# The final sums of a mixture-of-experts kernel: read array by array, and shared by VectorE and GpSimd

## The edit

SyncE waits for each array's scatters by themselves, and loads all eight batches of `acc[0]`, then of `acc[1]`, then of `acc[2]`. Before the first load it waits for TensorE's last tile, since the loads overwrite weights. The first two arrays are added batch by batch as soon as both have come: batches 0 to 3 on VectorE, 4 to 7 on GpSimd. The rest of a batch (third array, gate, residual) is done by VectorE for batches 0 to 5 and by GpSimd for 6 and 7. The stores go out in the order 0, 1, 2, 6, 3, 4, 5, 7. The third loads use one semaphore for each batch.

```diff
+        TAIL_POOL = [6, 7]
+        TAIL_DVE = [b for b in range(NB) if b not in TAIL_POOL]
+        TAIL_STORES = [0, 1, 2, 6, 3, 4, 5, 7]
...
+        def tail_two(eng, b):
+
+            eng.wait_ge(ld_two[b // 2], 64)
+            return eng.tensor_tensor(ACCR[:, b, 0, :], ACCR[:, b, 0, :], ACCR[:, b, 1, :], ALU.add)
+
+        def tail_rest(eng, st, b):
+
+            a0 = ACCR[:, b, 0, :]
+            third, loads = ld_third[b]
+            eng.wait_ge(third, 16 * (loads + 1))
+            st(eng, eng.tensor_tensor(a0, a0, ACCR[:, b, 2, :], ALU.add))
+            v = a0.rearrange("p (t d) -> p t d", t=TT)
+            st(eng, eng.tensor_tensor(v, v, spread(GBALL[:, b:b + 1, :], 1, TT), ALU.mult))
+            return eng.tensor_tensor(xboth(b), xboth(b), v, ALU.add)
...
+            sp.wait_ge(s["down_used"], G0 + NSH + NT)
             for h in range(SUMS):
                 sp.wait_ge(added[h], 16 * len(range(h, NT, SUMS)))
-            for b in range(NB):
-                for h in range(SUMS):
+                for b in range(NB):
                     sp.dma_start(ACCR[:, b, h, :].rearrange("p (t d) -> p t d", t=TT),
-                                 acc[h][b * T:(b + 1) * T, :].rearrange("(n p) d -> p n d", p=P)).then_inc(ld_acc[b // 2], 16)
-            for b in range(NB):
-                sp.wait_ge(s["tail_dve"], b + 1)
+                                 acc[h][b * T:(b + 1) * T, :].rearrange("(n p) d -> p n d", p=P))\
+                        .then_inc(ld_two[b // 2] if h + 1 < SUMS else ld_third[b][0], 16)
+            for b in TAIL_STORES:
+                if b in TAIL_POOL:
+                    sp.wait_ge(s["tail_pool"], TAIL_POOL.index(b) + 1)
+                else:
+                    sp.wait_ge(s["tail_dve"], TAIL_DVE.index(b) + 1)
                 sp.dma_start(out[b * T:(b + 1) * T, :].rearrange("(n p) d -> p n d", p=P), xboth(b)).then_inc(out_stored, 16)
...
+            for b in range(NB // 2, NB):
+                tail_two(po, b).then_inc(s["tail_two"], 1)
+            po.wait_ge(s["tail_two"], NB // 2)
+            po.wait_ge(gates_stored, 16 * (2 + NB))
+            for b in TAIL_POOL:
+                tail_rest(po, order, b).then_inc(s["tail_pool"], 1)
...
+            for b in range(NB // 2):
+                order(dve, tail_two(dve, b))
             dve.wait_ge(gates_stored, 16 * (2 + NB))
-            for b in range(NB):
-                a0 = ACCR[:, b, 0, :]
-                dve.wait_ge(ld_acc[b // 2], 32 * SUMS)
-                for h in range(1, SUMS):
-                    order(dve, dve.tensor_tensor(a0, a0, ACCR[:, b, h, :], ALU.add))
-                v = a0.rearrange("p (t d) -> p t d", t=TT)
-                order(dve, dve.tensor_tensor(v, v, spread(GBALL[:, b:b + 1, :], 1, TT), ALU.mult))
-                dve.tensor_tensor(xboth(b), xboth(b), v, ALU.add).then_inc(s["tail_dve"], 1)
+            for b in TAIL_DVE:
+                if b >= NB // 2:
+                    dve.wait_ge(s["tail_two"], b - NB // 2 + 1)
+                tail_rest(dve, order, b).then_inc(s["tail_dve"], 1)
```

More of the change, by code:

```diff
@@ L408, in adaln_two_layers @@
         ld_tile = [sem(f"ld_tile{i}") for i in range(4)]
-        ld_acc = [sem(f"ld_acc{i}") for i in range(NB // 2)]
+        ld_two = [sem(f"ld_two_sums{i}") for i in range(NB // 2)]
         sh_stored = [sem(f"shared_stored{i}") for i in range(2)]
@@ L442, in adaln_two_layers @@
             "lg_ps", "lmax", "lexp", "row_ps", "row_done", "row_set", "selected", "rank_ps", "placed",
-            "tail_dve")}
+            "tail_two", "tail_dve", "tail_pool")}
         rows_in = [sem(f"rows_in{c}") for c in range(2)]
@@ L506, in adaln_two_layers @@
         LAST_USED = 15
+        TAIL_POOL = [6, 7]
+        TAIL_DVE = [b for b in range(NB) if b not in TAIL_POOL]
+        TAIL_STORES = [0, 1, 2, 6, 3, 4, 5, 7]
+        ld_third = [(ld_tile[i], len(range(i, NTT + NT, 4))) for i in range(4)]
+        ld_third += [(kept[i], NB // 2) for i in range(2)] + [(sh_stored[i], NTT // 2) for i in range(2)]
+        def tail_two(eng, b):
[9 more added lines that the diff above has]
+            return eng.tensor_tensor(xboth(b), xboth(b), v, ALU.add)
         block = ctx.enter_context(nc.Block())
```

## The computation

```python
    x = x + ga * _L1_attn_ref(h, ...)
    h = _layernorm(x, axis=-1) * (1 + cb) + sb
    x = x + gb * _L1_ffn_ref(h, ...)

    def _L1_ffn_ref(...):            # x: 2048 tokens x 256
        scores = softmax(x @ gate_w.T)
        topk_w, topk_ids = top_k(scores, 6)      # then made to sum to 1
        out = sum over experts e:  combine[:, e] * swiglu(x, w13[e], w2[e])
        return out + swiglu(x, sw13, sw2)
```

## The kernel as it stood

| | before |
|---|---|
| median of three runs, us | 1019.76 (1018.54 to 1025.74) |
| the profiled execution's own time, us | 1019.37 |
| its span in the profile, us | 1017.6 |
| busy: TensorE / VectorE / ScalarE / GpSimd | 85% / 69% / 47% / 44% |
| the last scatter's start, us from the span's start | 981.01 |
| VectorE's last operation starts, us | 1014.32 |

### Profiler output for the unedited kernel

How to read it: one execution, slowest core, us unless ns; L and a number is a source line. 1 busy time by engine, 2 the same in 40 slices (tenths; PEclk the granted TensorE clock), 3 DMA queues, 4 the chain that set the end, 5 groups by cost and what they waited for, 6 DMA issues and landing times. The chain is left out here.

```text
span 1017.6 us, 20846 instructions
## 1 busy us (share of the span) xinstructions
PE 865.8 (85%) x6418; PEld 695.8 (68%) x6418; DVE 704.6 (69%) x2203; ACT 476.1 (47%) x1259; POOL 446.6 (44%) x478
## 2 busy tenths in 40 slices
PE   0687879999999999999998978976789999999940
PEld 0333665766767768667676677876778999999940
DVE  0574573675866957958778576679777787777838
ACT  0223316334354273353443633654566667666730
POOL 0142105042244462553443545445046777777740
PEclk9975998989989899999999999998999999999975
DMA  9893390741911101110111022853466888888767
GB/s 356 301 342 91 125 304 8 252 139 52 310 42 41 37 29 36 59 36 29 37 41 38 23 70 76 275 187 111 145 145 116 146 143 145 142 146 136 136 126 257
DMA packets 72792, 133.03 MB, mean 131 GB/s; under 512 B 8144, under 2 KB 63056, under 8 KB 71264
## 3 DMA queue, kind: packets, MB, share of 16 engines
q1 hardware_dynamic: 45296, 57.39, 18.5%
q0 software_dynamic: 20592, 28.72, 15.7%
q10 hardware_dynamic: 6800, 45.60, 13.2%
HBM read 96.13 MB, written 77.51 MB: 171 GB/s over the span
## 5 line engine op out<-in xcount | busy, mean ns | idle before, releaser
L794 POOL DMA_INDIRECT ffn_sums<-tile_y,tile_index x111 | 171.9, 1549 | 97.1 <-DVE tile_index L1598 37.9
L2065 PE MATMUL psum<-moe_weights,hT_ffn_high 128*128 (+1 forms) x572 | 130.1, 350 | 18.8 <-DVE hT_ffn_low L1603 18.7
L1283 DVE TENSOR_REDUCE minus_max<-psum 128x2 f32<-128x512 f32 (+1 forms) x192 | 119.1, 683 | 14.0 <-PE psum L1906 7.1
L711 POOL DMA_INDIRECT expert_rows<-token_rows,places x96 | 98.3, 1024 | 52.2 <-DVE places L1479 26.7
L680 POOL TENSOR_TENSOR hid_low<-hid,hid_high 128x256 fp32r<-128x256 f32 x64 | 47.4, 740 | 143.3 <-ACT hid_high L847 143.2
L2065 PEld LDWEIGHTS psum<-moe_weights,hT_ffn_high 128*128 128x128 f32 x572 | 91.4, 194 | 22.5 <-issue 20.5
L1354 DVE COPY ctx_raw<-psum 128x256 f32<-128x256 f32 x64 | 27.1, 424 | 80.6 <-PE psum L1961 80.1
L1603 DVE TENSOR_TENSOR hT_ffn_low<-psum,hT_ffn_high 128x256 fp32r<-128x256 f32 x127 | 53.9, 424 | 33.3 <-ACT hT_ffn_high L1055 32.8
L1901 PE MATMUL psum<-mask_bf,ident_bf 128*128 128x256 bf16 (+1 forms) x192 | 49.2, 326 | 28.5 <-DVE minus_max L1283 19.1
L2065 PE MATMUL psum<-moe_weights,hT_ffn_low 128*128 (+1 forms) x286 | 70.9, 330 | 0.0
L1018 ACT ACTIVATE hid<-psum 128x176 f32<-128x176 f32 x143 | 45.2, 316 | 47.2 <-PE psum L2065 45.2
(11 more groups left out here) (279 smaller groups left out, 2487.0 us busy)
## 6 DMA issues: line engine op xcount, KB each, us to landing
expert_rows<-in_padrows ACTq DMA_DIRECT2D x8, 4608.0 KB, 24.9
tile_rows<-expert_rows SPq DMA_DIRECT2D x111, 144.0 KB
moe_raw<-in_moe SPq DMA_DIRECT2D x6, 1216.0 KB, 7.7
acc_rows<-ffn_sums SPq DMA_DIRECT2D x24, 256.0 KB, 6.3
ffn_sums<-in_padrows ACTq DMA_DIRECT2D x2, 2048.0 KB, 36.0
setup_area<-in_wmod SPq DMA_DIRECT2D x2, 1536.0 KB, 12.8
w_raw<-in_w SPq DMA_DIRECT2D x1, 2048.0 KB, 21.8
setup_area<-in_wo SPq DMA_DIRECT2D x1, 2048.0 KB, 9.2
```

Of the source, the lines that this page charges most:

```text
L711: po.indirect_dma_start(xs[:, :], bass.IndirectOffsetOnAxis(ap=IDX[par][:, tt, k:k + 1], axis=0), HR[:, par, tt, :], None).then_inc(sent[p ...
L794: po.indirect_dma_start(acc[i % SUMS][:, :], bass.IndirectOffsetOnAxis(ap=IX[:, i:i + 1], axis=0), YS[:, i % 4, :], None, compute_op=ALU.a ...
L1283: dve.tensor_reduce(to, B_MAX[gg].rearrange("p (r t) -> p r t", r=REP if u == 0 else 2), AX.X, ALU.max, negate=True).then_inc(s["max_done" ...
L2065: ins = mm(out, x(k, xs_), w(k, ws), start=(n == 0), stop=(n == 5), skip_group_check=True)
```

## A guess before measuring

The kernel's end was taken to be bound by the last scatter, then loads, then VectorE's serial sums; earlier loads and sums shared with GpSimd save 6.5 us at most, 6 taken, giving 1013.5 us, range 1009 to 1018.

## Measured

Change in run time: +0.43%.

The changed kernel takes 1027.56 us (median of 20 executions, 1021.36 to 1031.04), the kernel before 1022.85 us in 20 executions beside it (1017.72 to 1027.43): a ratio of 1.0043, with a 95% interval from 1.0024 to 1.0062. It is slower by 4 to 5 us. The execution that was profiled took 1023.56 us, with a span of 1021.8 us.

The account below looks back on a forecast made before the run.

Parts of the forecast that it names:

- a gain of 6 us: At the kernel's end: the path ends 6.5 us earlier at most, of which 6 is taken, since stores run closer behind loads.
- 18 operations of 0.70 us: VectorE's last part: from 996, six batches of three operations, 12.6 us in all, to about 1008.5.
- the two engines take longer beside each other: Final sums: adding on the same memory doubles each operation; GpSimd's ten sums end at 1019, the kernel at about 1024 us.
- the sum: Kernel's end: loads from 981.1, third arrays from 996, VectorE done about 1008.5, GpSimd 1008; 6.5 us earlier at most.
- GpSimd's size: Final sums: a GpSimd sum of 512 elements takes some 1.26 us, between 0.92 for 352 and 1.47 for 608.
- The start of the loads: After the first array's last scatter: loads start at about 981.1 instead of 984.78, 3.7 us earlier.
- The third arrays: Final loads: 6.3 MB at 353 GB/s takes 18 us; first two arrays in at 995, third ones from 996 to 1001.
- GpSimd's forecast end at 1008: Final sums: GpSimd adds four pairs from 993.5 to 999, then two batches of three operations from 1000.3, to 1008.
- within 1%: Whole kernel: the time changes by no more than 1% either way, chance 0.85; the forecast was a 0.6% gain.

## Review

### Why the prediction was wrong

It forecast a gain of 6 us, with 1013.5 us; the kernel lost 4 to 5 us.

**The main cause: VectorE's operations were not 0.70 us long.** The prediction counted 18 operations of 0.70 us, 12.6 us, for VectorE's last part (third array, gate and residual of six batches), and put the case that the two engines take longer beside each other last, as its way to be wrong. That is the step that failed. In the change eight of these 18 take 1.63 to 1.75 us, all of them beside an addition or a product on GpSimd, and the part takes 20.2 us. With GpSimd's ten operations left out, and loads and VectorE's work unchanged, it takes 12.4 us, and the kernel goes from a ratio of 1.0043 to 0.9957 of the kernel before. That is the whole loss and more. The durations that the sum used were of VectorE beside an idle GpSimd.

The trace of the kernel before held a warning, far from its end. There an operation of VectorE on two operands in SBUF (the on-chip memory that holds the tiles), 64x256, took 4.51 us beside a long one of GpSimd:

```profile
48.12 4.49 POOL L685 TENSOR_TENSOR w_hadamard_low<-ctx_raw,w_hadamard_high 128x2048 fp32r<-128x2048 f32 x1 [21.43 <-ACT w_hadamard_high L828]
48.38 4.51 DVE L1246 TENSOR_TENSOR qk_low<-qk_rot,qk_high 64x256 fp32r<-64x256 f32 x1 [1.18 <-ACT qk_high L868]
```

The same operation takes 0.42 us at 118.05. At 48.38 it ended 0.28 us after GpSimd's. The prediction's sum used no such row.

**What they compete for** was narrowed by the second operand: with VectorE reading it from PSUM (the on-chip memory that TensorE's products go to, `psum` in the profile), its operations take 0.69 us beside GpSimd's, and GpSimd's 1.26 us beside VectorE's. So it is two operands in SBUF on VectorE's side that matter, not work on the two engines as such. The Trainium skill's page "SBUF — State Buffer" (section "SBUF: two separate sides") says that the two engines share one pair of SBUF ports, and that of an instruction of VectorE with two SBUF inputs and one of GpSimd that reads SBUF, the one that starts first holds the pair for its whole length while the other is blocked. The trace of the change agrees: the operation of GpSimd that starts first, at 1002.76, takes its usual time, and VectorE's eight long ones end 0.54 to 0.56 us after GpSimd's. That GpSimd's must read SBUF for it, no run here shows. A pair gets through in 1.68 us (VectorE's starts at 1002.92 and 1004.60), less than the 0.69 + 1.26 = 1.95 us of the two alone: each ends some 0.14 us sooner after the other than its own length (VectorE's 0.55 us against 0.69, GpSimd's 1.13 against 1.26), so a little of each still overlaps.

**GpSimd's size was right, alone.** The estimate of 1.26 us for 512 elements is what its operations take beside nothing or beside PSUM reads (1.25 to 1.27 us). When they start beside an operation of VectorE that reads SBUF twice, they take 1.59 to 1.71 us. GpSimd also began its sums at 995.9 instead of 993.5, and it ended at 1012.4, not 1008.

**The start of the loads was right, its value was not.** They start 3.6 us earlier, where 3.7 were forecast. VectorE's first sum starts 11.6 us after the last scatter instead of 11.7, because array-by-array reading puts the operands of the first two batches' sums at loads 1, 2, 9 and 10 instead of among the first six. The third arrays were to be there from 996; the first was at 998.2, and VectorE stood for 2.4 us: the sum let the loads run at 353 GB/s from 983, but DMA moved 147 GB/s from 980 to 985 and 330 from 985 to 990. With all sums left on VectorE and the loads in the new order, the ratio is 1.0008: this half of the change is worth nothing by itself.

**So 6 us was too much in any case.** Without the contention the changed end gains 3.5 us (33.1 against 36.6 us from the last scatter, the run without GpSimd's operations), and that run does not even do GpSimd's share. With VectorE's second operands in PSUM, and so both engines at full speed, the kernel gains 0.7 us in its profile (35.9 against 36.6), and no difference can be seen in the times (0.9994, interval 0.9956 to 1.0032): there GpSimd's closing drain, the last instruction of its program, ends the kernel, 6.8 us behind GpSimd's last operation. One addition on GpSimd after VectorE's last operation, put into the kernel without its ten, moved the end of the span from 33.1 to 38.7 us after the last scatter in the same way. The prediction's sum had no term for the drain. With one, GpSimd's forecast end at 1008 would have put the end of the span at about 1015, not at the 1011.7 that a time of 1013.5 means.

The range, 1009 to 1018, was built around the sum. The way of being wrong that was named, twice the time for each operation, is what happened in kind, but its 1024 us, close to the 1023.56 us of the profiled execution, fits by luck: there GpSimd was to end last, at 1019, and in the trace it ended at 1012.4 and VectorE at 1018.5. That the change stayed within 1%, which was given 0.85, says as little for the sum: it was a loss and not a gain.

### What to carry to other kernels

Before work is moved from VectorE to GpSimd, look for rows in which both engines run two-operand work on SBUF at once, anywhere in the trace; a duration of either alone says nothing of the pair. Here, the 10 operations taken off VectorE saved it 7.0 us, and their work on GpSimd cost it 7.8. Where VectorE had one operand in PSUM, the two did not disturb each other. Count an engine's closing drain when it is given the last work of a kernel, and when loads are reordered, ask which load the first consumer waits for, not when the first one starts.

### What the runs showed of the hardware

- A 128x512 f32 sum of two SBUF operands takes 0.69 us on VectorE and 1.26 us on GpSimd, each alone; started while the other engine is at such an operation, 1.63 to 1.75 us and 1.59 to 1.71 us. With one of VectorE's operands in PSUM, side by side, 0.68 to 0.69 us and 1.25 to 1.27 us.
- Loads did not lengthen VectorE's operations: in the kernel before, at 353 GB/s, and in the run without GpSimd's work, their longest at the end was 0.693 us.
- GpSimd's program ends with a drain of 8.1 to 8.4 us counted from the start of its last operation, after one operation as after ten; 6.8 us of it lie behind that operation's end. VectorE's takes 0.73 us. Where GpSimd's last operation is the last scatter, the drain took 9.4 us (the kernel before) to 12.3 us (without GpSimd's ten operations), and lay under the loads.
